# Layer 0 of a two-layer graph network: the order of scatter and combine, and where their two sums live

## The diff under test

PE does the scatter of period u before the combine of period u-1. `unit_window_ps` moves from bank 5, which it shared with `dense_ps`, to bank 0 beside the scatter's window. VectorE makes the next gathered one-hot and does the later stages ahead of both additions, and then adds the scatter's window and the combined window one after the other; the first of them waits for the combine as well. The scatter now also waits for the combined window of two periods ago to be added, and the dense multiplication only for the reduction, no longer for the addition. In the last period, all 25 compares of `pull_onehots_of(0, ...)`, which prepare layer 1, move behind `complete_sums()`; before, 13 stood ahead of the last reduction and 12 behind the last dense addition.

```diff
-        unit_window_ps = psum[0:ROW, 5, 3 * TILE:3 * TILE + UNIT_WINDOW]
+        unit_window_ps = psum[0:ROW, 0, 2 * TILE:2 * TILE + UNIT_WINDOW]
...
             def add_gathered(u):
                 start = tile_start(u * PERIOD + UNIT)
+                dve.wait_ge(scattered[0], u + 1)
                 if u > 0:
-                    dve.wait_ge(dense_added, u)
-                dve.wait_ge(scattered[0], u + 1)
+                    dve.wait_ge(combined, u)
+                    dve.wait_ge(dense_added, u - 1)
...
             def add_dense(u):
                 start = tile_start(u * PERIOD)
-                if u > 0:
-                    dve.wait_ge(gathered_added, u)
+                dve.wait_ge(gathered_added, min(u + 2, PERIODS))
+                if u == PERIODS - 1:
+                    dve.wait_ge(dense_added, u)
...
             # VectorE, period_step(u)
                 if u > 0:
                     reduce_unit(u - 1)
+                if u + 1 < PERIODS:
+                    gathered_onehot(u + 1)
+                later_stages(u)
+                add_gathered(u)
+                if u > 0:
                     add_dense(u - 1)
                 if u == PERIODS - 1:
-                    pull_onehots_of(0, range(FIRST_BLOCKS))
                     reduce_unit(u)
                     add_dense(u)
-                    pull_onehots_of(0, range(FIRST_BLOCKS, BLOCKS))
-                later_stages(u)
-                if u + 1 < PERIODS:
-                    gathered_onehot(u + 1)
-                add_gathered(u)
                 if u in CHUNK_PERIODS or u == PERIODS - 1:
                     complete_sums()
+                if u == PERIODS - 1:
+                    pull_onehots_of(0, range(BLOCKS))
...
             # TensorE, scatter_gathered(u)
+                if u > 1:
+                    pe.wait_ge(dense_added, u - 1)
...
             # TensorE, multiply_blocks(u, blocks)
-                        pe.wait_ge(dense_added, u)
+                        pe.wait_ge(dense_reduced, u)
...
             # TensorE, combine_slots(u)
                 pe.wait_ge(dense_reduced, u + 1)
+                if u == PERIODS - 1:
+                    pe.wait_ge(gathered_added, PERIODS)
+                    pe.wait_ge(dense_added, u)
...
             # TensorE, period_step(u)
+                scatter_gathered(u)
                 if u > 0:
                     combine_slots(u - 1)
                 if u == PERIODS - 1:
                     multiply_blocks(u, range(BLOCKS))
                     combine_slots(u)
-                scatter_gathered(u)
```

## The computation

```
h = relu(layernorm(x))
agg = segment_sum(h[src], dst);  deg = max(segment_sum(1, dst), 1)
x = x + (agg / deg) @ W.T + h @ B.T                       # layer 0
h = relu(layernorm(x))
msg = relu(h[src] + edge_attr @ We + be)
g = h + segment_sum(msg, dst)
x = x + relu(batchnorm(relu(g @ W1 + b1) @ W2 + b2))      # layer 1
```

## Baseline

| | |
|---|---|
| median of 3 runs | 731.64 us |
| the profiled execution | 733.9 us, span 732.1 us |
| PE busy | 603.8 us (82%) |
| VectorE (DVE) busy | 497.7 us (68%) |
| GpSimd (POOL) busy | 503.1 us (69%) |
| ScalarE (ACT) busy | 239.8 us (33%) |
| chain that ended last | POOL 45%, PE 16%, issue 16%, DVE 15% |

### One profiled run, no edit

One profiled execution on the slowest core, in us unless ns is written; L12 is line 12 of the kernel. 1 busy time (PEld: TensorE's weight loads), 2 busy tenths in 40 slices (PEclk: granted clock), 3 DMA queues, 4 the chain that ended last, 5 costly groups with the idle time before them and its releaser, 6 DMA issues.

```text
span 732.1 us, 13952 instructions
## 1 busy us (share of the span) xinstructions
PE 603.8 (82%) x5113; PEld 503.3 (69%) x5113; DVE 497.7 (68%) x1420; ACT 239.8 (33%) x506; POOL 503.1 (69%) x514
## 2 busy tenths in 40 slices
PE   0048988788788766999989989999989988989875
PEld 0038877778677645877867877777778777768664
DVE  6776868777878674676666776667756776665523
ACT  3467848686769420111111111111111111111112
POOL 9387777777674017777777777777777777777750
PEclk9999979999999977999998999999989999999985
DMA  6411112121211012222222222222322222222212
GB/s 146 103 31 40 41 42 53 41 54 39 50 39 39 1 28 59 67 65 74 73 67 61 67 71 64 67 64 68 80 57 73 64 67 68 67 61 53 53 33 66
DMA packets 39139, 43.05 MB, mean 59 GB/s; under 512 B 24095, under 2 KB 27601, under 8 KB 39065
## 3 DMA queue, kind: packets, MB, share of 16 engines
q0 software_dynamic: 15808, 24.31, 14.8%
q1 hardware_dynamic: 18188, 11.63, 5.9%
q10 hardware_dynamic: 5069, 6.14, 2.6%
HBM read 38.44 MB, written 3.60 MB: 57 GB/s over the span
## 4 chain that ended last, share of the span: by engine, by line
POOL 45%; PE 16%; issue 16%; DVE 15%; ACT 3%; DMA 2%; DVEq 1%; ACTq 1%; SPq 0%; POOLq 0%
POOL rows L494 45%; DVE shared L638 7%; PE psum L1390 6%; PE psum L1298 3%; PE psum L1376 3%; PE psum L1399 1%; ACT h L981 1%; DVE dense_sum L742 1%; PE psum L1307 1%; DVE block_stats L513 1%; DVE x_mid L854 1%; DMA x_sb<-x 1%; DVE shared L698 1%; PE psum L1458 1%; PE psum L1213 1%
## 5 line engine op out<-in xcount | busy, mean ns | idle before, releaser
L494 POOL DMA_INDIRECT rows<-feature_table,src_idx x338 | 333.8, 988 | 142.5 <-issue 102.7
L1240 PE MATMUL psum<-h_parts,shared 125*128 125x288 bf16 x1950 | 258.3, 293 | 2.3 <-issue 2.3
L1240 PEld LDWEIGHTS psum<-h_parts,shared 125*128 125x128 f16 x1950 | 195.8, 101 | 58.9 <-issue 5.5
L445 POOL DMA_INDIRECT rows<-feature_table,src_idx x156 | 152.7, 979 | 61.3 <-issue 56.0
L1120 ACT ACTIVATE message<-message 128x384 f32<-128x384 f32 x104 | 54.4, 523 | 324.7 <-DVE message L671 308.6
L698 DVE TENSOR_SCALAR shared<-centred_src,constants_sb 125x384 f16<-125x384 f16 x650 | 159.3, 318 | 1.1 <-PE psum L1240 0.2
L671 DVE TENSOR_TENSOR message<-rows,psum 128x384 f32<-128x384 f32 x104 | 45.2, 476 | 130.3 <-DMA rows<-feature_table,src_idx 130.3
L1390 PE MATMUL psum<-h_parts_space,shared 125*120 125x291 bf16 x650 | 109.1, 301 | 0.6 <-DVE shared L716 0.6
L1224 PE MATMUL psum<-onehot,message 128*96 128x76 f32 x832 | 90.3, 266 | 4.1 <-ACT message L1120 4.1
L1390 PEld LDWEIGHTS psum<-h_parts_space,shared 125*120 125x120 f16 x650 | 88.8, 141 | 6.7 <-issue 0.8
L1376 PE MATMUL psum<-shared 128*128 128x300 f16 x260 | 59.6, 314 | 40.7 <-ACT shared L1033 21.2
(11 more groups left out here) (107 smaller groups left out, 357.1 us busy)
## 6 DMA issues: line engine op xcount, KB each, us to landing
rows<-feature_table,src_idx POOLq DMA_INDIRECT x494, 2.4
edges<-edge_attr SPq DMA_DIRECT2D x104, 64.0 KB
pulled_src<-pulled_sources ACTq DMA_DIRECT2D x26, 187.5 KB
feature_table<-h SPq DMA_DIRECT2D x6, 210.0 KB
x_sb<-x SPq DMA_DIRECT2D x3, 210.0 KB
out<-x_mid SPq DMA_DIRECT2D x3, 210.0 KB
feature_table<-h SPq DMA_DIRECT2D x4, 126.0 KB
feature_table<-h SPq DMA_DIRECT2D x2, 168.0 KB
```

Of the source, the lines that this page charges most:

```text
L445: nc.gpsimd.indirect_dma_start(out=rows[:, u % SLOTS, j, 0:FEAT], out_offset=None, in_=tables[0], in_offset=bass.IndirectOffsetOnAxis(ap=s ...
L494: nc.gpsimd.indirect_dma_start(out=rows[:, k, j, 0:FEAT], out_offset=None, in_=tables[1], in_offset=bass.IndirectOffsetOnAxis(ap=src_idx[: ...
L1240: last = nc.tensor.matmul(psum[:, bank, 0:3 * FEAT], pull_onehot[batch % 2][:, b, tile * TILE:(tile + 1) * TILE], h1_parts[:, b].rearrange ...
```

## Measured

Faster: a run takes 0.54% less time than it did.

The changed kernel takes 729.18 us (median of 20 runs, 725.18 to 733.46) against 733.16 us of the kernel before in the same comparison. The ratio is 0.9946, with a 95% interval of 0.9926 to 0.9967: a real gain of about 4 us, or half a per cent, where 15 us were forecast. The profiled execution has a span of 727.8 us against 732.1 us.

A forecast was written before the change was run, and what follows sets the result against it. GpSimd's gathers pace layer 1; in layer 0 TensorE and VectorE hand the period to each other. About 16 us from 25 periods, less 1 to 2 us for gathers, end even: about 15 us, so 717 us, range 710 to 724.

The forecast's parts named there:

- layer 0's gain comes off the end nearly whole: Layer 1: its gathers start when layer 0's last feature rows are written, so time lost by layer 0 shortens the end.
- the scatter would cover most of the reduction: Layer 0 periods: with the scatter first, its 1.0 us covers the reduction; TensorE gains most of its 0.70 us idle.
- VectorE's two additions could end 1.2 to 1.3 us after the reduction: Layer 0 period: one-hot fills VectorE's 0.68 us wait, then additions of 0.25 and 0.20 us; 1.96 us before.
- the period that the forecast read: Layer 0 period of the kernel before, with the reduction ending at 236.70 and the second addition at 238.66.
- every one of 25 periods gains 0.65 us: Layer 0 loop: whichever of TensorE and VectorE leads, 0.65 us off each of 25 periods, about 16 us.
- The 1 to 2 us set aside for the gathers: Young layer 0 loop: a period's six gathers need 7.5 us with little in hand; 1 to 2 us taken off.
- the end of layer 0 comes out even: Last period: compares, about 6 us, stand ahead of the last update, but the neighbour product starts earlier under them; counted even.

## Afterwards

### Why the prediction was wrong

**That layer 0's gain comes off the end nearly whole was right.** Layer 1's first gather starts 4.24 us earlier (271.98 to 267.74 us) and the span is 4.3 us shorter; from that gather to the end it is 460.1 us in both.

**That the scatter would cover most of the reduction was right.** TensorE's waits for the reduction in layer 0 fell from 16.4 to 3.6 us in total, VectorE's for the combine from 18.0 to 2.1 us.

**The step that failed: that VectorE's two additions could end 1.2 to 1.3 us after the reduction.** They end after 1.76 us, in the period that the forecast read (1.96 us before) and in the next one (1.90 us before). The step counted the one-hot and the additions as if they followed one another without a gap, and did not see the register load that the second addition needs. Each addition goes to a column whose number is first loaded from memory into a register. In the old order the dense addition's load ran while VectorE reduced, and the other one's load left no idle time behind the one-hot; in the new order the dense addition's load stands in the queue behind the first addition, with little to run under. It shows as 0.63 us between the two additions in most periods, 14.7 us in 25. The period that the forecast read also held a split of 0.55 us for a later stage, which the 1.2 to 1.3 us left out; the next period has none and ends no sooner.

This load is the main cause of the missing gain that the runs isolate: it holds 4.6 of the 10 us by which the 25 periods fell short (5.95 us gained, 16 forecast). With the load moved ahead of both additions, and every wait kept, the gap fell from 0.63 to about 0.15 us, the mean of ten plain periods (with no sums or features of a chunk to finish and no chunk's own product to add) from 6.34 to 5.99 us, and the 25 periods from 194.58 to 189.99 us. That kernel's span is 719.3 us against 727.8, but 3.0 us of this difference lie in layer 1's gathers and 0.9 us ahead of the first reduction, and are not shown to be the load's. With the load made twice in its place, the gap grew to 1.09 to 1.24 us in most periods, the 25 periods to 204.64 us and the time to 738.58 us in its one run. The completion of the first addition, which the second waits for in all three kernels, is not what fills the gap. The Trainium skill, Perfetto Trace Analysis, section Sequencer Loop, says that an engine's sequencer reads its instructions one after another, pushes engine instructions into a queue and executes control instructions itself. The trace agrees in this: between the two additions the load stands as pieces of 0.12, 0.18 and 0.02 us of VectorE's queue, not of VectorE, and its place in the program decided whether its time was seen.

**That every one of 25 periods gains 0.65 us was wrong in size.** For plain periods it was what the new order is worth once the load is out of the way: 6.60 us before, 5.99 us with the load ahead, a gain of 0.61 us; the change as made got 0.26 us. With the load ahead the 25 periods still lack 5.7 us of the 16, and two groups hold most of that.

- The five periods that finish a chunk of sums lack 2.2 us: they sum to 58.66 us before, 58.76 us after, 57.57 us with the load ahead. There the neighbour product needs both additions, so the order of the two saves little: from the end of the reduction to that product it was 2.20 us before (242.88 + 0.46 to 245.54) and 2.07 us after (237.80 + 0.46 to 240.33), and TensorE, ahead by one scatter, only waits longer, 1.61 us instead of 0.74.
- Of the five behind them, which finish the features of a chunk, the four that are not the last of all lack 2.0 us: 31.53 us before, 30.65 us after, 30.94 us with the load ahead. There VectorE stands 1.2 us for the two register loads, whether one of them lies between the additions or both ahead of them.

In some of the chunk periods TensorE, after a stretch in which it was busy for 1.25 of 3 us, worked at the lower of its two clocks, 1.2 GHz (granted clock 0.50 at 209 to 212 us of the changed kernel, where a pair of count matmuls took 0.71 us instead of 0.42). The kernel before has such stretches too (0.70 on average over 90 to 107 us), and from 40 to 262 us the granted clock is 0.95 in both, so the loop as a whole did not lose its gain to the clock. What these two groups could gain in another way was not tested.

**The 1 to 2 us set aside for the gathers were not needed.** No scatter waited for rows, and the layer 0 gathers' wait for a free slot went from 5.3 us to none.

**That the end of layer 0 comes out even was wrong by 1.53 us.** From the last reduction to layer 1's first gather it took 14.56 us before and 16.09 us after. The neighbour product does run under the compares, but it ends at 254.2 us, and the compares at 259.5 us; then two splits, which used to run under that product, take another 1.3 us, and only then does the last update begin. Standing ahead of the update, the compares cost 5.2 us: with them behind it the same stretch took 10.90 us, and the time was 0.99 of the kernel before instead of 0.9946.

### What to carry to other kernels

When two instructions that wait on another engine are drawn together to save one wait, look at what used to run under that wait and under the work between them, register loads above all: they are not busy time of any engine, and appear only as a gap once nothing covers them. Load the registers early enough that other work of the engine still covers them: one load moved under the one-hot gave a plain period 0.35 us, and moved to where nothing ran beside it, it gave nothing. And work that is moved to "behind the last sum" is still ahead of whatever the next stage needs; ask which instruction the next stage starts from, and put the work behind that one.

### What the runs showed of the hardware that was not expected

One load of a column number from SBUF into a VectorE register cost 0.5 to 0.6 us of the engine's time where nothing ran beside it: the gap between two additions was about 0.15 us with none between them, 0.63 us with one and 1.24 us with two in most periods. The trace has three pieces of VectorE's queue for it, the load, a register operation and the check of the number's bounds, of 0.31, 0.18 and 0.02 us; with the short issue times between them they come to this cost. The chain of waits, which shows 0.12 us for the first of them when the rest lies under an addition, under-counts it.

Single gathers of layer 1 took longer than the usual 0.94 us, not at the same places in all runs. The first one took 5.14 us before, 5.16 us after and 5.14 us with the load made twice; with the load ahead the first took 1.07 us and the second 3.81 us, and with the compares behind the last update the first took 2.58 us. Another of 3.14 us at 644.63 us before, and of 3.25 us at 639.69 us after, has no counterpart in those two. From the first gather to the end they take 457.1 and 456.3 us, 3.0 and 3.8 us less than the 460.1 us before and after (460.0 us with the load twice). Nearly all of that is the gathers' own time: 330.9 and 330.2 us busy against 333.8 before and 333.7 after, while their idle time for issue is 102.7 us in every one. So this comes on top of what they gain in layer 0; why these gathers take long is open.
